# Graph attention on one core: two bin reads and the rescaling stand elsewhere in their engines' order

**Profiler page.** One profiled execution on the slowest core, in us unless ns is written; L12 is line 12 of the kernel. 1 busy time (PEld: TensorE's weight loads), 2 busy tenths in 40 slices (PEclk: granted clock), 3 DMA queues, 4 the chain that ended last, 5 costly groups with the idle time before them and its releaser, 6 DMA issues. The chain is left out here.

```text
span 3889.4 us, 66101 instructions
## 1 busy us (share of the span) xinstructions
PE 2806.0 (72%) x16108; PEld 1990.8 (51%) x16109; DVE 2082.9 (54%) x4968; ACT 1367.8 (35%) x3914; POOL 2249.0 (58%) x2248
## 2 busy tenths in 40 slices
PE   5189500588888888884599299999999751599990
PEld 1078400244444444442455078888887431589890
DVE  8321100688878878876443478888888242011112
ACT  0123100367776767763123133333332230122220
POOL 3677777577777777776677566666665004211115
PEclk8599755699998999997699599999999855799995
DMA  4334200233333333363100333323324010444633
GB/s 110 108 111 143 80 2 2 64 74 78 75 75 75 76 76 78 74 74 32 23 9 10 115 86 86 86 85 86 85 85 75 6 41 1 144 157 141 200 82 119
DMA packets 204562, 304.05 MB, mean 78 GB/s; under 512 B 61911, under 2 KB 148223, under 8 KB 203732
## 3 DMA queue, kind: packets, MB, share of 16 engines
q0 software_dynamic: 90784, 168.35, 18.9%
q1 hardware_dynamic: 102772, 125.08, 10.1%
q10 hardware_dynamic: 10944, 9.97, 0.8%
HBM read 235.41 MB, written 67.76 MB: 78 GB/s over the span
## 5 line engine op out<-in xcount | busy, mean ns | idle before, releaser
L811 POOL DMA_INDIRECT att_got<-feat,att_rowidx x588 | 596.0, 1014 | 210.9 <-issue 160.7
L1420 POOL DMA_INDIRECT conv_got<-xtab,conv_rowidx x500 | 483.4, 967 | 294.8 <-DVE conv_msg L1527 163.9
L296 POOL DMA_INDIRECT table<-l0a_rec,l0a_addr x469 | 456.4, 973 | 217.4 <-issue 146.8
L1472 PE MATMUL conv_pf<-conv_wf,conv_act 128*128 128x256 f32 x2000 | 453.5, 380 | 0.0
L977 PE MATMUL att_psum<-att_f,att_onehot 128*128 128x260 f32 x1176 | 369.7, 442 | 75.6 <-DVE l_acc L877 63.1
L1472 PEld LDWEIGHTS conv_pf<-conv_wf,conv_act 128*128 128x128 f32 x2000 | 380.2, 190 | 64.9 <-issue 0.5
L884 DVE TENSOR_REDUCE att_tmax<-att_pmax 128x4 f32<-128x2048 f32 x147 | 336.2, 2287 | 33.8 <-PE att_pmax L1025 33.4
L1438 ACT ACTIVATE conv_act<-conv_p,conv_bf 128x512 f32<-128x512 f32 x250 | 158.4, 684 | 503.0 <-PE conv_p L1464 503.0
L296 POOL DMA_INDIRECT table<-recs_rec,recs_addr x255 | 266.5, 1045 | 117.8 <-issue 77.8
L1916 DVE TENSOR_TENSOR moe_hid<-moe_gatev,moe_p 128x512 f32<-128x512 f32 x76 | 52.3, 688 | 484.8 <-ACT moe_gatev L1896 484.8
L916 ACT ACTIVATE att_f<-att_got,att_ex 128x64 f32<-128x64 f32 x1176 | 308.3, 335 | 0.0
(11 more groups left out here) (340 smaller groups left out, 4996.5 us busy)
## 6 DMA issues: line engine op xcount, KB each, us to landing
moe_w<-in_L_ffn_w SPq DMA_DIRECT2D x96, 512.0 KB
feat<-proj_out SPq DMA_DIRECT2D x30, 1040.0 KB
results<-moe_y ACTq DMA_DIRECT2D x76, 128.0 KB
att_got<-feat,att_rowidx POOLq DMA_INDIRECT x588
conv_got<-xtab,conv_rowidx POOLq DMA_INDIRECT x500
xtab<-ln_row SPq DMA_DIRECT2D x60, 128.0 KB, 1.7
table<-l0a_rec,l0a_addr POOLq DMA_INDIRECT x469, 2.1
table<-recs_rec,recs_addr POOLq DMA_INDIRECT x469, 2.1
```

What stands on the lines that cost most here:

```text
L296: self.nc.gpsimd.indirect_dma_start(out=self.table, out_offset=bass.IndirectOffsetOnAxis(ap=self.addrs[:, j:j + 1], axis=0), in_=self.recs ...
L811: nc.gpsimd.indirect_dma_start(out=got[u][:, k, :], out_offset=None, in_=feat, in_offset=bass.IndirectOffsetOnAxis(ap=rowidx[:, g * K + k: ...
L1420: nc.gpsimd.indirect_dma_start(out=got[g % 3][:, k, :], out_offset=None, in_=xtab, in_offset=bass.IndirectOffsetOnAxis(ap=rowidx[:, g * K ...
L1472: ins = nc.tensor.matmul(pf[b][:, k, :], act1[s3][:, h, (2 * b + k) * P:(2 * b + k + 1) * P], wf2[:, h, :], start=(h == 0), stop=(h == 1))
```

**Starting point.**

| | us |
|---|---|
| time, median of 3 runs (3884.84 to 5634.35) | 3889.8 |
| the profiled execution, its own time | 3891.15 |
| its span in the profile | 3889.4 |
| PE busy | 2806.0 (72%) |
| DVE busy | 2082.9 (54%) |
| ACT busy | 1367.8 (35%) |
| POOL busy | 2249.0 (58%) |

**Computes.**

```python
feat_src_e = feat_all[edge_type, edge_src]
e = leaky_relu(el + er, negative_slope=0.2)
m = segment_max(e, edge_dst)
ex = exp(e - m[edge_dst])
denom = segment_sum(ex, edge_dst)
h = segment_sum(ex / denom[edge_dst] * feat_src_e, edge_dst)
```

**Patch.** ScalarE read the bin and rescaled the accumulator for group t-4 in step t, in front of the negated mask. It now does both for group t-3 in step t: the bin is read behind the negated mask, and the rescaling stands behind the turned mask, in front of the products of the last tile. TensorE read the bin between its transposes and the sums of group t-3; it now reads it behind the sums of the first two tiles.

```diff
@@ ScalarE, step @@
-                if 4 in parts:
-                    bin4 = bin_of(act, t - 4)
                 if 3 in parts:
                     g = t - 3
...
                     nc.scalar.activation(f[(u - 3) % 2][:, :, :, HD], below[:, :, :], ACT.Exp).then_inc(col_ready, 1)
-                if 4 in parts:
-                    g = t - 4
-                    wait_positive(act, acc_done, g)
-                    act.wait_ge(keep_ready, g + 1)
-                    for h in range(HEADS):
-                        nc.scalar.activation(shrunk[:, h, :], flat(acc[:, bass.ds(bin4, 1), h, :]), ACT.Copy,
-                                             scale=keep[s4][:, h:h + 1]).then_inc(shrunk_ready, 1)
                 if 0 in parts:
                     act.wait_ge(oh_ready, t + 1)
...
                 if 3 in parts:
                     g = t - 3
+                    bin3 = bin_of(act, g)
                     act.wait_ge(ex_ready, g + 1)
...
                     products(ON_DVE)
...
                     nc.scalar.activation(flat(ohT[u][:, :, :]), pT[:, 0:K * P], ACT.Identity, bias=c["ones"][:, 0:1], scale=1.0 / BIG).then_inc(ohT_ready, 1)
                 if 3 in parts:
+                    g = t - 3
+                    wait_positive(act, acc_done, g)
+                    act.wait_ge(keep_ready, g + 1)
+                    for h in range(HEADS):
+                        nc.scalar.activation(shrunk[:, h, :], flat(acc[:, bass.ds(bin3, 1), h, :]), ACT.Copy,
+                                             scale=keep[s3][:, h:h + 1]).then_inc(shrunk_ready, 1)
                     for k in range(ON_DVE + 1, K):
                         products(k)
@@ TensorE, step @@
                     ins.then_inc(turned, 1)
-                    bin0 = bin_of(pe, t)
                 if 3 in parts:
                     g = t - 3
                     wait_positive(pe, acc_done, g)
                     pe.wait_ge(col_ready, g + 1)
                     pe.wait_ge(f_ready, g + 1)
-                    sums(g, range(ON_DVE + 1))
+                    sums(g, range(ON_DVE))
+                if 0 in parts:
+                    bin0 = bin_of(pe, t)
+                if 3 in parts:
+                    sums(t - 3, [ON_DVE])
```

**Effect.** The kernel needs nearly the same time, 0.17% more.

| | before | after |
|---|---|---|
| time, median | 3890.91 us (20 runs) | 3897.19 us (20 runs, 3889.55 to 3908.53) |
| ratio after to before, 95% interval | | 1.0017 [1.0010, 1.0025] |
| the profiled execution | 3891.15 us | 3902.56 us |

The change made the kernel slower by 6.3 us, or 0.17%. The time lies inside the predicted range (3876 to 3900 us), but it moved the other way than the 2 us that were forecast. The profiled execution of after is one of the longer ones: its span is 11.4 us longer (3889.4 to 3900.8 us), so its trace shows the kinds of loss larger than the median has them.

A forecast was written before the change was run, and what follows sets the result against it. The prediction took GpSimd's indirect DMAs to bound the attention stage, unchanged at 7.2 us a group, so only the drain's 2 us came off: 3889.8 - 2 = 3888 us, with 3876 to 3900 us holding it 8 times in 10.

The forecast's parts named there:

- GpSimd sets the pace: Attention stage: GpSimd's indirect DMAs feed the loop without rest, 1.32 us each, 7.2 us a group, untouched by the change.
- ScalarE takes the moved work in: ScalarE behind the turned mask: 1.14 us of idle time before its next exponential absorbs the moved 1.05 us of rescaling.
- 2.8 us of slack become 1.8: Gather slot freed by the last tile's products: they end about 1.05 us later, still before the next gather into it.
- a sign of this: GpSimd in the attention stage: already released by ScalarE's products 47 times, by 1.0 us at most.
- its case for the other side: Gathers: each group's starts up to 1.05 us later, 147 groups add 154 us, 4044 us; chance of over 2% slower 0.02.
- The forecast gain of 2 us in the drain: Drain behind the last gather: one rescaling of 1.05 us and some idle before it go, -2 us once.
- Hidden, as said: the bin reads: Attention loop: TensorE's and ScalarE's bin reads come off stretches that GpSimd hides, so no term in the sum.

**Why the prediction was wrong.**

**Main cause.** The change put 1.05 us of rescaling on ScalarE in front of the products that free a gather slot, and GpSimd, whose indirect DMAs feed this stage, came to a slot that was not yet free, or had only just come free, in 18 groups instead of 5 (of the 143 that use a slot again; one execution each). Such groups are called held here. Its waiting grew by 8.3 us between the two traces, the time by 6.3 us in the median. With these two neighbours swapped (the products first, everything else as changed) the kernel took 3887.8 us instead of 3897.2 us, level with the kernel before (ratio 0.9993 [0.9984, 1.0002]). Four idle ScalarE instructions at the same place in the unchanged kernel cost as much as the whole change: 1.0017 [1.0009, 1.0026] against 1.0017 [1.0010, 1.0025].

**Right: GpSimd sets the pace.** The prediction read 1.32 us per DMA without rest, and 7.2 us a group, and this held. The 1082.2 us from the first to the last gather, less the first wait of 16.5 us, are 7.3 us for each of 147 groups, and the timed medians moved only where GpSimd's idle time before its gathers did (210.9 to 211.8 us without the loss, 216.3 to 224.0 us with it), though not in proportion, since each idle time is from one execution. The Trainium skill, page "GPSIMD Engine Reference", section "Key points", says that indirect and gather DMAs can only be issued from GpSimd; the trace agrees as far as it goes, all 588 gathers stand on GpSimd's rows.

**Right: ScalarE takes the moved work in.** Its idle time before the next exponential was 1.14 us in one step before and 0.54 us in one after. It didn't become the limit: with the same work in the step and the products first, the loss was gone.

**The step that failed: "2.8 us of slack become 1.8".** The prediction took the 2.8 us between the products' end and the gather into their slot, read in one group away from any half-speed stretch of TensorE's clock, for all 147, and so put the cost of the later products at nothing. Two things were wrong with it. The 2.8 us are the whole pause, and a gather never began less than 0.77 us after the products, so the slack was 2.0 us. And the pause is a distribution: its median over 143 groups was 3.66 us before, but in 5 of them it was already at 0.77 to 0.81 us, and in 15, with those 5, it was under 1.82 us, so that 1.05 us of delay uses it up. Taking 1.05 us off each pause of the trace of before and adding up by how much of it a gather would have to start later to keep its 0.77 us gives 8.5 us; the waiting in the trace of after grew by 26.5 - 18.2 = 8.3 us. It is a rough estimate, as it leaves out what one hold does to the next group; the traces of the two other runs that keep the rescaling out of the products' way give 13.1 us (TensorE's read moved alone) and 10.7 us (products first).

The prediction had seen a sign of this (GpSimd released by the products 47 times, by at most 1.0 us), but used it only in its case for the other side, at a flat 1.05 us for each of 147 groups (154 us). Most of those 47 were no holds at all: their idle time was the 0.30 us that stands before every DMA. The mechanism of that case was right and its size was not. Of the 8.3 us, 1.0 us is the first wait for a slot (16.46 to 17.43 us), which grew alike in every run with more ScalarE work ahead of the products (17.43 and 17.47 us), and the rest is spread over the other held groups.

**Which groups.** The recorded TensorE clock stood at 1.2 GHz (granted clock 0.5) for the first 43 us from the first gather before and 42 us after, and then up to the last gather it fell from 2.4 to 1.2 GHz again and again, for 3.4 to 17.1 us at a time: 25 times before and 21 times after, 123 us in all in each. With the rescaling in front of the products, most held groups lie close behind such a stretch. This is the longest hold of the kernel after, in its timeline:

```profile
1544.57 0.63 PE L1024 MATMUL att_pmax<-all_identb,att_away 128*128 128x512 bf16 x1
...
1549.00 2.29 DVE L884 TENSOR_REDUCE att_tmax<-att_pmax 128x4 f32<-128x2048 f32 x1 [2.13 <-PE att_pmax L1026]
1549.29 2.92 PE L975 MATMUL att_psum<-att_f,att_onehot 128*128 128x260 f32 x6
1549.54 0.69 ACT L941 ACTIVATE att_onehotT<-att_pT,all_ones 128x512 bf16<-128x512 bf16 x1 [2.11 <-PE att_pT L982]
1550.12 1.05 ACT L947 ACTIVATE att_shrunk<-l_acc,att_keep 128x65 f32 x4
1551.08 1.05 ACT L916 ACTIVATE att_f<-att_got,att_ex 128x64 f32<-128x64 f32 x4
...
1552.94 0.97 POOL L811 DMA_INDIRECT att_got<-feat,att_rowidx  x1 [3.21 <-ACT att_f L916]
```

The mask's matmul took 0.63 us instead of 0.39 and six sums 2.92 us instead of 1.55; VectorE waited 2.13 us and ScalarE 2.11 us for TensorE, the rescaling went first, and GpSimd stood still for 3.21 us. Only about 1 us of that is the rescaling's; the rest is the late loop. From the seventh group on (141 groups), the gathers that began in such a stretch or within 8 us of its end were 45 before and 40 after. Their median pause was 3.66 us before and 1.91 us after, that of the others 3.88 and 3.03 us. All 3 groups held before were among them, 15 of the 16 held after, and 14 of 16 with ScalarE's part alone, but only 6 of 10 with the four idle ScalarE instructions in the unchanged kernel. The Trainium skill, page "TensorE: Matmul & The Clock Gate", section "HAM oscillation — how this bites in real kernels", tells of kernels whose TensorE clock falls back and rises again inside a loop; the trace agrees, with only the granted levels 0.5 and 1.0 in its records.

The clock is not the only candidate. Now and then a gather lands late: VectorE waited 2.0 us or more for one 15 times in the trace of before and 15 times in that of after, and at most of these places its add into the accumulator came late too and TensorE stood idle for the add. One such place in the timeline of after:

```profile
1528.49 0.17 DVE L862 TENSOR_TENSOR att_z<-att_ers,att_got 128x16 f32<-128x16 f32 x1 [2.65 <-DMA att_got<-feat,att_rowidx]
...
1529.92 1.67 PE L975 MATMUL att_psum<-att_f,att_onehot 128*128 128x260 f32 x3 [2.16 <-DVE l_acc L877]
```

In the kernel after, 12 of the 21 falls of the clock came within 6 us behind the end of such a wait (10 of 25 before), and 14 of the 16 held groups within 25 us behind one (45 of 141 groups lie so). Late gather, idle TensorE, low clock and hold often come one behind the other, and no kernel was run with a steady clock or with steady gathers. So which of them makes the slack short is not shown.

**The forecast gain of 2 us in the drain is not shown.** The prediction took 2 us off the stretch behind the last DMA, for a rescaling that goes. The stretch did shrink, from 24.11 to 21.90 us, but its length went with TensorE's clock. The row of before:

```profile
1784.40:1808.50 24.10, 17.92 (x72) 8.87 (x70) 12.21 (x34) 12.10 (x51) 0.01 (x1) 0.71 0.09 9
```

and of after:

```profile
1796.70:1818.60 21.90, 14.90 (x72) 7.49 (x70) 12.22 (x34) 11.46 (x47) 0.01 (x1) 0.92 0.09 10
```

These are windows (stretch; its length; busy us of PE, PEld, DVE, ACT and POOL, each with its count; then the granted clock, the DMA share and GB/s). The same 72 TensorE instructions took 17.92 us at a clock of 0.71 and 14.90 us at 0.92. With ScalarE's part alone the clock in this stretch was 0.72 and the stretch 24.50 us long, no shorter than the 24.11 us of before at 0.71. With TensorE's read moved alone, and the rescaling where it had been, it was 22.3 us at 0.85. And in both traces the last add into the accumulator waited for TensorE's sums, 4.04 us before and 3.29 us after, not for the rescaling:

```profile
1806.45 0.42 DVE L877 TENSOR_TENSOR l_acc<-att_shrunk,att_psum 128x260 f32 x1 [4.04 <-PE att_psum L977]
```

```profile
1816.52 0.43 DVE L877 TENSOR_TENSOR l_acc<-att_shrunk,att_psum 128x260 f32 x1 [3.29 <-PE att_psum L975]
```

Some of a gain may be there at a high clock: two earlier adds of this stretch waited 0.55 us each for the rescaling before and none did after, and with TensorE's read moved alone the last add waited for the rescaling (2.44 us).

**Hidden, as said: the bin reads.** With TensorE's read moved alone the time was 1.0004 [0.9995, 1.0012] of that before. ScalarE's read was never moved by itself; with the products first both reads stood at their new places and nothing was lost.

**What stays open.** The traces of the kernel with TensorE's read moved alone (3.32 us) and of the one with the products first (3.31 us) have a median pause 0.3 us under that of the kernel before; whether that is the read's doing was not settled, and the time did not show it. The new wait of the rescaling for VectorE's add (30.9 us in 23 waits over the stage) also stands in front of the products. In the trace of after it stood right before the products of 3 of the 18 held groups (2.58, 1.55 and 0.70 us), and GpSimd's gaps there were 0.42, 0.36 and 0.37 us, hardly above its usual 0.30 us. The run with the four idle instructions shows that the loss comes without this wait, not that it costs nothing. Of the 11.4 us between the two profiled executions, 1.3 us arose before the first gather and 2.6 us in longer DMAs. Nothing here ties these to the change.

**What to carry to other kernels.**

Work moved into another engine's idle time is free only if nothing behind it in that engine's order gives the bottleneck its next slot: put the instructions that free a buffer for the feeding engine first, and the work that only has to be done by the next step behind them. Read the slack as a distribution over the whole stage, its shortest tenth above all, and not from one step of the timeline, and take off what the hand-over itself needs (0.77 us here): a shift of 1 us against a median slack of 2.9 us cost 6 us, because some groups had little or none. An idle time in a row that equals the gap before every instruction of that engine (0.30 us here) is no wait, whoever is named as the one that ended it.

**What the runs showed of the hardware.**

No gather began less than 0.77 us after the end of the ScalarE products that freed its slot, in any of the six traces, while GpSimd's back-to-back DMAs are 0.30 us apart. So, as an estimate from these two figures, products that end just as GpSimd comes free cost it about 0.47 us, and they must end that much earlier to cost nothing.

The granted TensorE clock fell in the middle of a stage in which TensorE was busy for about 86% of the time (171.56 of 200 us from 800 us on, before): 25 times before and 21 times after, although every group is the same work.
